# Table and score prologues as hardware loops, and a per-tile wait on the last adjacency scatters

## The chip, the cores and the metric

The kernel runs on one core of one Trainium2 chip. The metric is device time in microseconds (us) of one execution. A core has five engines that run their own instruction streams and meet at semaphores: TensorE (PE; its weight loads are listed as PEld), VectorE (DVE), ScalarE (ACT), GpSimd (POOL) and SyncE (SP). An instruction can wait until a semaphore has reached a value, and can raise one when it ends. DMA queues move data between HBM and the on-chip memory (SBUF); matrix products land in PSUM.

## What is computed

A graph network of four blocks on 3750 nodes with 256 features and 63750 edges sorted by destination. Cut to what matters here:

```
h = relu(layernorm(x))                                    # block 0: relational attention, 8 relations, 4 heads
feat_all = einsum('ni,rhid->rnhd', h, conv_weights)       # table: one row per (node, relation)
el, er = sums of feat_all[type, src] * attn_l, feat_all[type, dst] * attn_r
e = leaky_relu(el + er);  alpha = softmax of e over the edges of one dst
x = x + segment_sum(alpha * feat_all[type, src], dst) + h_bias
x = x + gcn(relu(layernorm(x)))         # block 1: sums over neighbours, softmax over 10 clusters
x = x + gine_mlp(relu(layernorm(x)))    # block 2: sums over neighbours, edge net, 256-1024-1024-256
x = x + sage(relu(layernorm(x)))        # block 3: mean over neighbours, two 256x256 products
```

Blocks 1 to 3 all need sums over neighbours. The kernel builds a count matrix for them once, the adjacency matrix `a_d` in HBM: entry (source, destination) is the number of such edges.

## The kernel before, in words

Nodes stand in 30 tiles of 128 (`NT` = 30), edges in 500 tiles of 128 (`T` = 500).

**Prologue.** Three things go on side by side from about 118 us to 475 us of the span.

- The table. For each node tile t and each quarter q of the relations (120 pairs, `table_part`) TensorE multiplies the transposed features `HT` with the weights `WALL` into PSUM bank 4 + q. ScalarE copies the bank to the staging buffer `STAGE` (line 616) and, after four of them, issues the write of the tile to `feat_d` in HBM (line 623), 30 writes in all. `tab_ps` tells ScalarE that a bank is full, `tab_free` tells TensorE that it is empty.
- The er scores. Edge tiles are handled ten at a time, 50 steps (`IT` = 50) of two halves. TensorE (`er_half`, lines 901 and 902) needs ten register values per step, loaded at line 914. VectorE (`er_step`) makes the one-hot matrices from rows that SP loads, and reduces the products. VectorE runs this as a loop already, as does SP; TensorE and ScalarE are written out.
- The counts. Per step, five edge tiles get the multiplicity of their edges: `counts` of ScalarE for three of them (lines 597 and 602), of VectorE for two; then `values` (line 1445) puts five columns into `VAL` and raises `val_ready`.

GpSimd writes those counts into `a_d` with indirect DMAs, one per edge tile (`scatter`, line 525). It has to wait until the zeros of `a_d` have landed (`a_zero`), then issues the scatters of the first 250 tiles (`SOON`), five for each `val_ready`. It then waits for the end of the er scores (`er_all`) and for the table (`stage_out0`, `stage_out1`), and turns to the gathers.

**Attention loop.** GpSimd gathers the table rows of an edge tile into one of 60 slots of `RING` (`gather`, line 534; 60 is 3 * `NB`). The gather of tile t waits until the sums of tile t - 60 are done: `agg_ps`, which starts at 20 and is raised by TensorE once per edge tile (`gat_sum`, last instruction at line 959). ScalarE scales the rows (line 673), TensorE sums them by destination (lines 957 and 959) and runs the edge net (984, 997), VectorE adds the sums (line 1588). From gather `LEAD` = 85 on, every fourth gather is followed by one scatter of the other tiles (`scatter_late`), whose counts come out of this same loop (`val_batch`). After the last gather come the scatters that are left, up to tile 498 (`TR` = 499).

**After the loop** VectorE and ScalarE finish block 0 and prepare block 1 (`home`; line 1681 writes `Y` and raises the mark `y_ready`). SP waits for all scatters (`a_set`, four semaphores) and for `y_ready`, and only then loads `a_d` for the sums of block 1 (TensorE line 1108). Blocks 1, 2 and 3 follow one after the other.

SP holds the queue of the loads in program order, GpSimd the queue of gathers and scatters, ScalarE the writes of the table.

Of the kernel before, what the change touches and what calls it, by code (L numbers as in the profile page):

```python
# [13 lines left out]
P = 128  # L14
# [4 lines left out]
ACT = mybir.ActivationFunctionType  # L19
AX = mybir.AxisListType.X  # L20
DVE = mybir.EngineType.DVE
PE = mybir.EngineType.PE
# [24 lines left out]
def gnn(nc, x, src, dst, edge_attr, edge_type, conv_w, attn_l, attn_r, h_bias, gcn_w, gcn_b, cluster,  # L47
        eps, ee_w1, ee_b1, ee_w2, ee_b2, w1, b1, g1, be1, w2, b2, g2, be2, w3, b3, bn_g, bn_b,
        gamma, beta, w_l, b_l, w_r, out):
    N, D = x.shape  # L50
    E = src.shape[0]
    R, H, _, DH = conv_w.shape
    RH = R * H
# [4 lines left out]
    NT = -(-N // P)  # L58
    NJ = NT // 2
    NTAIL = N - (NT - 1) * P  # L60
    NPAD = NT * P
    LB, LT = 4, 125
    T = LB * LT
    IT = T // 10
# [5 lines left out]
    RW = D + H  # L70
    NB = 20
# [5 lines left out]
    feat_d = nc.dram_tensor("feat_d", (NPAD, R * RW), F32).ap()  # L77
    h2_d = nc.dram_tensor("h2_d", (NPAD, D), F32).ap()
    AD = 512 + NPAD
    TR = T - 1  # L80
# [8 lines left out]
    with ExitStack() as ctx:  # L89
# [6 lines left out]
        PS = ctx.enter_context(nc.psum_tensor("PS", [P, 8, 512], F32))  # L96
# [7 lines left out]
        BG = sb("BG", [P, 15872])  # L104
# [38 lines left out]
        WALL = ACF[:, 0:4096].rearrange("p (c n) -> p c n", c=2)  # L143
# [93 lines left out]
        SAME0 = SLF[:, 2 * CT * P:5 * CT * P // 2].bitcast(BF16).rearrange("p (k n) -> p k n", k=CT)  # L237
        CA = 3
        DIFF = SA[:, 5688:5688 + CA * P].rearrange("p (k n) -> p k n", k=CA)
        IDENTB = IOTA[:, 0:P // 2].bitcast(BF16)  # L240
        SG = BG[:, 0:2 * NPAD].rearrange("p (c n) -> p c n", c=2)
        VB = OHB[:, 0:1024].rearrange("p (c n) -> p c n", c=2)
# [16 lines left out]
        def s(name):  # L259
            if name not in S:  # L260
                S[name] = sem(name)
            return S[name]
# [70 lines left out]
        def rows(d, t):  # L333
            return d[bass.ds(t * P, P), :]
# [4 lines left out]
        def _(sp):  # L339
# [149 lines left out]
            load(out[(NT - 1) * P:N, :], X[0:NTAIL, NT - 1, :], "out")  # L489
            sp.wait_ge(s("out"), 16 * (NT // 5 + 1))  # L490
            for i in range(2):
                sp.wait_ge(s(f"stage_out{i}"), 16 * NJ)

        @block.gpsimd
        def _(pool):
# [50 lines left out]
            pool.wait_ge(s("dve_mark"), DVE_MARKS["er_all"])  # L546
            pool.wait_ge(s("idx_ready"), 2)
            for i in range(2):
                pool.wait_ge(s(f"stage_out{i}"), 16 * NJ)
            def scatter_late(n):  # L550

                if (n - SOON) % CB == 0:
# [3 lines left out]
            counted = SOON  # L556
            for t in range(T):
                gather(t)
                if t >= LEAD and (t - LEAD) % 4 == 0:
                    scatter_late(counted)  # L560
                    counted += 1
            for n in range(counted, TR):
                scatter_late(n)
            pool.wait_ge(s("l3_d"), 7 * (NJ - 1) + 1)
            pool.memset(SG, 0.0).then_inc(s("acc_zero"), 1)  # L565
# [2 lines left out]
        def _(act):  # L568
# [19 lines left out]
            act.wait_ge(s("small_in"), 16 * 15)  # L588
            act.activation(B1C, B1C, ACT.Relu).then_inc(s("b1_relu"), 1)

            def counts(u):

                if u:
                    act.wait_ge(s("act_counts"), u)
                act.wait_ge(s(f"rows{u % 2}_in1"), 32 * (u // 2 + 1))
                for k in range(CA):
                    last = act.activation(DIFF[:, k, :], KEYR[:, u % 2, k, :], ACT.Abs, scale=-1.0,
                                          bias=KEY0[:, CT * u + k:CT * u + k + 1])
                step(last)
                for k in range(CA):  # L600
                    n = CT * u + k
                    last = act.activation(DIFF[:, k, :], DIFF[:, k, :], ACT.Relu, scale=-1.0, bias=1.0,
                                          accum_out=MULT0[:, n:n + 1])
                last.then_inc(s("act_counts"), 1)

            act.wait_ge(s("elr_done"), 2 * 4)
            counted = 0
            for t in range(NT):
                i = t % 2
                if t >= 2:  # L610
                    act.wait_ge(s(f"stage_out{i}"), 16 * (t // 2))
                act.activation(STAGE[:, i, :, D:RW], ELS[:, t, :].rearrange("p (r h) -> p r h", r=R),
                               ACT.Copy).then_inc(s("tab_el"), 1)
                for q in range(4):
                    act.wait_ge(s("tab_ps"), 4 * t + q + 1)
                    act.activation(STAGE[:, i, 2 * q:2 * q + 2, 0:D], PS[:, 4 + q, :].rearrange("p (r n) -> p r n", r=2),
                                   ACT.Copy).then_inc(s("tab_free"), 1)
                    while counted < IT and 4 * NT * (counted - 1) <= (4 * t + q) * IT:
                        counts(counted)
                        counted += 1  # L620
                act.wait_ge(s("tab_free"), 4 * t + 8)
                act.wait_ge(s("tab_el"), t + 1)
                act.dma_start(rows(feat_d, t), STAGE[:, i, :, :].rearrange("p r n -> p (r n)")).then_inc(s(f"stage_out{i}"), 16)

            for i in range(2):
                act.wait_ge(s(f"stage_out{i}"), 16 * NJ)
            act.wait_ge(s("cont_ready"), 1)
            act.activation(SUMS[:, :, :].rearrange("p a n -> p (a n)"), bc(EPSC[:, 0:1], [P, 5 * AW]), ACT.Copy,
                           scale=0.0).then_inc(s("acc_zero"), 1)
# [210 lines left out]
        def _(pe):  # L840
# [44 lines left out]
                last = pe.matmul(PS[:, 6, 0:K], CSR[:, c, :], GW[:, c, :], start=(c == 0), stop=(c == 1))  # L885
            last.then_inc(s("pe_mark"), 1)

            def table_part(t, q):
                pe.wait_ge(s("tab_free"), 4 * t + q + 1)
                for c in range(2):  # L890
                    last = pe.matmul(PS[:, 4 + q, :], HT[:, c, t * P:(t + 1) * P], WALL[:, c, q * 512:(q + 1) * 512],  # L891
                                     start=(c == 0), stop=(c == 1))
                last.then_inc(s("tab_ps"), 1)

            def er_half(u, h, qs):
                pe.wait_ge(s("oht_ready"), 2 * u + h + 5)
                pe.wait_ge(s("er_done"), 2 * u + h + 1)
                for k in range(5):
                    o = PS[:, h, k * 3 * RH:(k + 1) * 3 * RH]
                    q = qs[5 * h + k]  # L900
                    pe.matmul(o, OHT[:, h, 0, k * P:(k + 1) * P], ERB[:, bass.ds(q, 3 * RH)], start=True, stop=False)
                    last = pe.matmul(o, OHT[:, h, 1, k * P:(k + 1) * P], ERB[:, bass.ds(q + 3 * RH, 3 * RH)],
                                     start=False, stop=True)
                last.then_inc(s("er_ps"), 1)

            pe.wait_ge(s("dve_mark"), DVE_MARKS["base_row"])
            pe.matmul(PS[:, 3, 0:T], ONES[0:1, :], BROW, start=True, stop=True).then_inc(s("pe_mark"), 1)
            halves = 0
            for n in range(4 * NT):
                table_part(n // 4, n % 4)  # L910
                if halves * 4 * NT <= n * 2 * IT:
                    u, h = halves // 2, halves % 2
                    if h == 0:
                        _, qs = nc.values_load_multi_w_load_instructions(
                            QR[:, 10 * u:10 * u + 10], engines=[PE], min_val=0, max_val=(NT - 1) * 3 * RH,
                            skip_runtime_bounds_check_because="clamped to the last node tile when it was computed")
                    er_half(u, h, qs)
                    halves += 1
            assert halves == 2 * IT

            def soft_turn(b):
                pe.wait_ge(s("e_in"), b + 1)
# [369 lines left out]
        def _(dve):  # L1292
# [140 lines left out]
            def counts(u, b):  # L1433

                for k in range(CA, CT):
                    n = bass.ds(CT * u + k, 1)
                    last = ts(SAME0[:, k, :], KEYR[:, b, k, :], KEY0[:, n], 0.0, ALU.is_equal, ALU.add,
                              accum_out=MULT0[:, n])
                step(last)

            def values(u):

                v = bass.ds(CT * u, CT)
                dve.wait_ge(s("act_counts"), u + 1)
                cp(VAL[:, v], MULT0[:, v]).then_inc(s("val_ready"), 1)

            def er_step(u, following=None):
# [525 lines left out]
```

## Time and profile before

| what | value |
|---|---|
| median of 3 runs | 3196.53 us (3194.02 to 3200.34) |
| the profiled execution | 3193.89 us, span of the instructions 3192.1 us |
| busy: PE, DVE, ACT, POOL | 2826.7, 1826.8, 1345.0, 1020.0 us of the span |
| mean granted TensorE clock | 0.932 |
| instructions | 48300 |
| POOL in tenths, slices of 80 us | `3177777777677767775000000000000000000000` |
| PE in tenths | `1789965999999999983879999799999999999998` |

The span is the time from the first to the last instruction of the profiled execution. Each digit of the last two rows is the busy share of one of 40 equal slices, in tenths. GpSimd is busy from slice 2 to 18 and hardly at all afterwards, TensorE is near full except around slices 5 and 17 to 20. A timeline row reads: start in us, duration in us, engine, line, operation, output <- input, shape, count, and in brackets the idle time of the engine just before it with what ended that time; "issue" means that nothing in the profile shows a cause.

### The profile page before, as it was taken

The numbers are of one execution on the slowest core, as the hardware profiler recorded it, in microseconds if no ns is written. First come the engines' busy times: TensorE is split into PE (matmuls) and PEld (weight loads), VectorE is DVE, ScalarE is ACT, GpSimd is POOL, SyncE is SP. The second block draws the span as 40 slices with busy tenths as digits, with TensorE's granted clock in tenths as the row PEclk, the third lists the DMA queues.
The fourth block names the chain that finished last, engine by engine and source line by source line (L and its number), as shares of the span: only waits on it lengthen the run. The fifth ranks groups of instructions, "written<-read, shape, count | busy, mean of one in ns | idle before, by whom it ended". The sixth has DMA issues, their size and how long they took to land.

```text
span 3192.1 us, 48300 instructions
## 1 busy us (share of the span) xinstructions
PE 2826.7 (89%) x14984; PEld 1864.2 (58%) x14984; DVE 1826.8 (57%) x5022; ACT 1345.0 (42%) x4115; POOL 1020.0 (32%) x1048
## 2 busy tenths in 40 slices
PE   1789965999999999983879999799999999999998
PEld 1544435998999898873234444455555555545446
DVE  6577773888788877775044433255555555513334
ACT  1255554887888788852004000144444444300000
POOL 3177777777677767775000000000000000000000
PEclk6599986999999999975969999899999999999999
DMA  8977754433333333210934333300000000132232
GB/s 238 401 208 215 213 154 114 111 100 95 94 96 94 96 93 98 51 53 3 329 117 125 103 101 96 106 7 3 7 5 5 7 5 5 41 100 70 84 102 78
DMA packets 245035, 320.91 MB, mean 101 GB/s; under 512 B 121468, under 2 KB 162085, under 8 KB 240741
## 3 DMA queue, kind: packets, MB, share of 16 engines
q1 hardware_dynamic: 191412, 182.34, 20.4%
q0 software_dynamic: 49104, 104.11, 11.2%
q10 hardware_dynamic: 4320, 31.95, 2.6%
q8 instruction: 108, 1.77, 0.2%
q14 instruction: 91, 0.74, 0.1%
HBM read 240.69 MB, written 77.59 MB: 100 GB/s over the span
## 4 chain that ended last, share of the span: by engine, by line
PE 56%; POOL 13%; DVE 10%; issue 7%; ACT 5%; DMA 4%; DVEq 3%; another core or an unknown queue 0%; SPq 0%; POOLq 0%
PE PS L1173 17%; PE PS L1018 15%; POOL a_d L525 12%; PE PS L959 5%; PE PS L984 5%; PE PS L997 5%; PE PS L842 3%; DMA BG<-a_d 3%; ACT BG L673 2%; DVE BG L1724 2%; DVEq L1603 2%; ACT SL L756 1%; POOL BG L534 1%; DVE AL L1811 1%; PE PS L1141 1%
## 5 line engine op out<-in xcount | busy, mean ns | idle before, releaser
L534 POOL DMA_INDIRECT BG<-feat_d,IDXST x500 | 488.9, 978 | 203.5 <-issue 115.5
L525 POOL DMA_INDIRECT a_d<-VAL,IDXS x499 | 495.9, 994 | 173.4 <-issue 153.9
L1173 PE MATMUL PS<-BG,SL 128*128 128x512 f32 (+1 forms) x1440 | 534.8, 527 | 12.2 <-ACT SL L756 12.2
L673 ACT ACTIVATE BG<-BG,SL 128x64 f32<-128x64 f32 x2000 | 513.5, 337 | 0.0
L1588 DVE TENSOR_TENSOR SUMS<-SUMS,PS 128x640 f32 x500 | 409.0, 818 | 166.2 <-PE PS L959 150.1
L1173 PEld LDWEIGHTS PS<-BG,SL 128*128 128x128 f32 x1440 | 273.9, 193 | 250.6 <-issue 222.4
L565 POOL MEMSET BG<- 128x7680 f32 x1 | 6.5, 6499 | 1294.9 <-DVE MV L1855 1294.9
L959 PE MATMUL PS<-OHB,BG 128*128 128x128 f32 x2000 | 332.6, 289 | 0.0
L997 PE MATMUL PS<-OHB,X 128*128 128x128 f32 x2000 | 313.1, 279 | 1.7 <-DVEq L1566 1.7
L997 PEld LDWEIGHTS PS<-OHB,X 128*128 128x128 f32 x2000 | 283.4, 193 | 14.1 <-issue 1.8
L984 PE MATMUL PS<-W1A,X 65*128 65x256 f32 x1000 | 271.0, 394 | 3.0 <-ACT X L647 0.9
L959 PEld LDWEIGHTS PS<-OHB,BG 128*128 128x128 f32 x2000 | 265.0, 193 | 0.2
L743 ACT ACTIVATE SM<-SM,EPSC 128x1 f32<-128x1 f32 x60 | 17.7, 295 | 540.9 <-DVE SM L1816 540.9
L891 PE MATMUL PS<-SUMS,BG 128*128 128x512 f32 x480 | 237.8, 626 | 0.0
L1018 PE MATMUL PS<-AL,BG 128*128 128x512 bf16 (+1 forms) x924 | 194.8, 370 | 3.9 <-ACT BG L722 2.6
L654 ACT ACTIVATE X<-PS 128x512 f32<-128x512 f32 x250 | 148.9, 595 | 115.6 <-PE PS L984 114.4
L1018 PE MATMUL PS<-AL,SUMS 128*128 128x512 bf16 (+1 forms) x912 | 188.7, 364 | 2.8 <-DVE X L1927 2.8
L984 PEld LDWEIGHTS PS<-W1A,X 65*128 65x128 f32 x1000 | 172.1, 192 | 32.2 <-ACT X L647 15.1
L756 ACT ACTIVATE SL<-PS,COL 128x128 f32<-128x128 f32 x480 | 174.1, 476 | 26.0 <-PE PS L842 25.9
L842 PE MATMUL PS<-IDENT,X 128*128 128x128 f32 (+3 forms) x600 | 131.6, 268 | 57.5 <-DVE X L1507 18.6
L1724 DVE TENSOR_TENSOR SUMS<-SUMS,OHB 128x2 f32 x499 | 81.6, 163 | 159.2 <-issue 93.9
L1724 DVE TENSOR_TENSOR BG<-BG,OHB 128x2 f32 x499 | 81.4, 163 | 144.6 <-issue 86.1
(301 smaller groups left out, 4119.6 us busy)
## 6 DMA issues: line engine op xcount, KB each, us to landing
BG<-a_d SPq DMA_DIRECT2D x171, 256.0 KB, 4.3
AL<-a_d SPq DMA_DIRECT2D x137, 256.0 KB, 2.6
a_d<-BG POOLq DMA_DIRECT2D x30, 1088.0 KB, 40.6
feat_d<-SUMS ACTq DMA_DIRECT2D x30, 1040.0 KB
BG<-rel_d SPq DMA_DIRECT2D x100, 160.0 KB
SL<-key_d SPq DMA_DIRECT2D x50, 320.0 KB
X<-in_edge_attr_dram SPq DMA_DIRECT2D x124, 128.0 KB
SUMS<-a_d SPq DMA_DIRECT2D x52, 256.0 KB, 2.6
```

What stands on the lines that cost most here:

```text
L525: pool.indirect_dma_start(a_d.rearrange("n (w o) -> (n w) o", o=1), bass.IndirectOffsetOnAxis(ap=IDXS[:, t:t + 1], axis=0), VAL[:, t:t + 1 ...
L534: pool.indirect_dma_start(RING[:, t // NB % 3, t % NB, :], None, feat_d.rearrange("n (r d) -> (n r) d", r=R), bass.IndirectOffsetOnAxis(ap ...
L673: last = act.activation(m, m, ACT.Copy, scale=EXT[:, b % 2, k, 1 + q:2 + q])
L842: return pe.transpose(out_ap, in_ap, IDENT[0:k, 0:k])
L891: last = pe.matmul(PS[:, 4 + q, :], HT[:, c, t * P:(t + 1) * P], WALL[:, c, q * 512:(q + 1) * 512], start=(c == 0), stop=(c == 1))
L959: last = pe.matmul(at[:, (c + 1) * P:(c + 2) * P], RING[:, b % 3, k, c * P:(c + 1) * P], OH[:, k % 10, :], start=True, stop=True)
L984: last = pe.matmul(EDGE_HIDDEN[:, k * D:(k + 1) * D], EAT[v % 2][:, 2 * q + k, :], W1A[:, :], start=True, stop=True)
L997: pe.matmul(SUM_AT[n % 3][:, (3 + c) * P:(4 + c) * P], HM[v % 2][:, k, c * P:(c + 1) * P], OH[:, n % 10, :], start=True, stop=True)
L1018: last = pe.matmul(PS[:, 4 * (g % 2) + 2 * c + o // 512, 0:m], lhs(t, part)[:, c * P:(c + 1) * P], rhs[:, o:o + m], start=(t == 0 and part ...
L1173: last = pe.matmul(PS[:, to + q, 0:width], lhs[:, i, c, :], w[:, c, q * width:(q + 1) * width], start=(c == 0), stop=(c == kc - 1))
L1588: add = tt(a, a, SUM_AT[n % 3].rearrange("p (a n) -> p a n", a=5), ALU.add)
L1724: step(tt(a, a, held[:, :, n:n + 1], ALU.add))
```

## The change

TensorE's part of the prologue becomes a loop of 10 trips over three node tiles and five steps, ScalarE's a loop of 5 trips over six node tiles and ten steps. [...] Several semaphores get an offset so that each wait has a positive value. The counts of ScalarE stand 1.2 table quarters later than before.

On GpSimd the scatters between the gathers stand three gathers later (behind gather 88, 92, ... and not 85, 89, ...), which makes 103 of them in place of 104. Of the scatters behind the last gather, now 146 in place of 145, number i (from 0) waits until the sums of edge tile number 442 + i, counted from 1, are done, and from the 59th on until all 500 are.

```
@@ HTS = ER[:, 0:3 * D].rearrange("p (i c n) -> p i c n", i=3, c=2)        # new
@@ gpsimd
             for t in range(T):
                 gather(t)
-                if t >= LEAD and (t - LEAD) % 4 == 0:
+                if t >= LEAD and (t - LEAD + 1) * 1 // 4 > (t - LEAD) * 1 // 4:
                     scatter_late(counted)
                     counted += 1
-            for n in range(counted, TR):
+            for i, n in enumerate(range(counted, TR)):
+                pool.wait_ge(s("agg_ps"), 20 + min(T - 3 * NB + 2 + i, T))
                 scatter_late(n)
@@ scalar
             act.wait_ge(s("elr_done"), 2 * 4)
-            for t in range(NT):
-                ...
-                    while counted < IT and 4 * NT * (counted - 1) <= (4 * t + q) * IT:
-                        counts(counted)
+            act.wait_ge(s("dve_mark"), DVE_MARKS["er_parts"])
             for i in range(2):
-                act.wait_ge(s(f"stage_out{i}"), 16 * NJ)
+                act.activation(HTS[:, i, :, :], HT[:, :, i * P:(i + 1) * P], ACT.Copy).then_inc(s("tab_el"), 1)
+                act.sem_inc(s(f"stage_out{i}"), 16)
+            with act.Fori(0, NT // 6) as w:
+                step.enter(w, 10)
+                counted = 0
+                for j in range(6):
+                    t, i = 6 * w + j, j % 2
+                    for c in range(2):
+                        last = act.activation(HTS[:, (j + 2) % 3, c, :], BG[:, bass.ds(c * NPAD + (t + 2) * P, P)], ACT.Copy)
+                    last.then_inc(s("tab_el"), 1)
+                    act.wait_ge(s(f"stage_out{i}"), 16 * (3 * w + j // 2 + 1))
+                    ...
+                        while counted < 10 and 24 * counted <= 10 * (4 * j + q) + 12:
+                            counts(w, counted)
+                            counted += 1
@@ tensor
-            def table_part(t, q):
+            def table_part(t, i, q):
                 pe.wait_ge(s("tab_free"), 4 * t + q + 1)
+                if q == 0:
+                    pe.wait_ge(s("tab_el"), 2 * t + 1)
                 for c in range(2):
-                    last = pe.matmul(PS[:, 4 + q, :], HT[:, c, t * P:(t + 1) * P], WALL[:, c, q * 512:(q + 1) * 512],
+                    last = pe.matmul(PS[:, 4 + q, :], HTS[:, i, c, :], WALL[:, c, q * 512:(q + 1) * 512],
                                      start=(c == 0), stop=(c == 1))
-            for n in range(4 * NT):
-                table_part(n // 4, n % 4)
-                if halves * 4 * NT <= n * 2 * IT:
+            with pe.Fori(0, NT // 3) as w:
+                halves = 0
+                for n in range(12):
+                    table_part(3 * w + n // 4, n // 4, n % 4)
+                    if halves * 12 <= n * 10:
+                        ...
@@ vector, values(u)
-                dve.wait_ge(s("act_counts"), u + 1)
+                dve.wait_ge(s("act_counts"), u + 2)
```

The end of GpSimd's stream of gathers (L534 before, L535 now) and scatters (L525 before, L526 now) before, with what each instruction waits for; `x12` stands for twelve alike, and further groups of thirteen stand between these rows and the last gather:

```order
L525 DMA a_d<-VAL,IDXS 16711680x1 [waits val_batch]
L525 DMA a_d<-VAL,IDXS 16711680x1 x12
L525 DMA a_d<-VAL,IDXS 16711680x1 [waits val_batch]
L525 DMA a_d<-VAL,IDXS 16711680x1
L565 MEMSET BG 128x7680 [waits l3_d]
```

And now:

```order
L526 DMA a_d<-VAL,IDXS 16711680x1 [waits val_batch,agg_ps]
L526 DMA a_d<-VAL,IDXS 16711680x1 [waits agg_ps] x12
L526 DMA a_d<-VAL,IDXS 16711680x1 [waits val_batch,agg_ps]
L526 DMA a_d<-VAL,IDXS 16711680x1 [waits agg_ps]
L567 MEMSET BG 128x7680 [waits l3_d]
```

Nothing moved here; each scatter behind the last gather got a wait for TensorE's count of summed tiles.

TensorE in the prologue before: a table quarter (L891), then the register load (L914) and the first products of an er half (L901, L902):

```order
L891 MATMUL PS<-SUMS,BG 128x512 [waits tab_free]
L891 MATMUL PS<-SUMS,BG 128x512
L914 TENSOR_LOAD BG
L901 ISA [waits er_done,oht_ready]
L901 MATMUL PS<-BG,SUMS 128x96
```

The same place now (L911 is the table quarter, L936 the load, L921 the product):

```order
L909 ISA [waits tab_free]
L911 MATMUL PS<-SUMS,BG 128x512 [waits tab_el]
L911 MATMUL PS<-SUMS,BG 128x512
L936 ISA
L936 TENSOR_LOAD BG
L916 ISA
L917 REGISTER_ALU [waits oht_ready]
L921 ISA [waits er_done]
L921 MATMUL PS<-BG,SUMS 128x96
```

The order of the work is the same; register instructions (ISA, REGISTER_ALU) that work out semaphore values and addresses have come between.

## Rows read from the trace of the kernel before

**Rows 1.** Page, chain that ended last: shares of the span by engine.

```profile
PE 56%; POOL 13%; DVE 10%; issue 7%; ACT 5%; DMA 4%; DVEq 3%; another core or an unknown queue 0%; SPq 0%; POOLq 0%
```

**Rows 2.** Chain of waits, end of the scatters: start us, us, what.

```profile
1494.05 19.87 DMA a_d<-VAL,IDXS
...
1514.08 4.44 DMA BG<-a_d
...
1518.65 5.46 PE PS L1108 x14
```

**Rows 3.** Waits of 1490 to 1520 us: waiter <- releaser: total, times, longest.

```profile
PE PS L1108 <- DMA BG<-a_d: 49.0, 1, 49.0
```

**Rows 4.** Timeline of VectorE: the instruction that raises `y_ready`.

```profile
1470.22 0.47 DVE L1681 TENSOR_TENSOR BG<-BG,DG 128x300 f32<-128x300 f32 x1
```

**Rows 5.** Timeline of GpSimd: last gather; first, 58th and last scatter behind it.

```profile
1304.73 0.95 POOL L534 DMA_INDIRECT BG<-feat_d,IDXST  x1 [0.30 <-issue]
1305.98 1.34 POOL L525 DMA_INDIRECT a_d<-VAL,IDXS  x1 [0.30 <-issue]
...
1379.10 0.96 POOL L525 DMA_INDIRECT a_d<-VAL,IDXS  x1 [0.30 <-issue]
...
1494.05 0.95 POOL L525 DMA_INDIRECT a_d<-VAL,IDXS  x1 [0.30 <-issue]
```

**Rows 6.** Line 1588, 1304.7 to 1403 us: count, ns min/median/max, first and last start.

```profile
L1588 DVE TENSOR_TENSOR SUMS<-SUMS,PS x61: 792/821/824, 1304.2 to 1401.9; 128x640 f32 x61
```

**Rows 7.** Two stretches: length, busy us (count) of PE, PEld, DVE, ACT, POOL; clock.

```profile
1304.00:1402.00 98.00, 94.40 (x707) 88.08 (x706) 68.71 (x119) 82.95 (x294) 74.53 (x78) 1.00 0.14 31
1200.00:1298.00 98.00, 93.57 (x697) 86.92 (x697) 70.78 (x145) 80.50 (x289) 68.52 (x71) 1.00 0.38 97
```

**Rows 8.** Line 534, whole span: what ended GpSimd's idle time before a gather (us, times).

```profile
  issue: 115.5, 377
  PE PS L959: 88.0, 123
```

**Rows 9.** Timelines of the prologue on GpSimd, VectorE and ScalarE.

```profile
152.18 1.03 POOL L525 DMA_INDIRECT a_d<-VAL,IDXS  x1 [18.84 <-DMA a_d<-BG]
...
183.19 0.17 DVE L1445 CAST VAL<-BG  x1 [0.26 <-DVE SL L1437]
...
184.14 0.96 POOL L525 DMA_INDIRECT a_d<-VAL,IDXS  x1 [0.30 <-issue]
...
452.14 0.17 DVE L1445 CAST VAL<-BG 128x5 bf16<-128x5 f32 x1
453.71 0.33 ACTq L623 DMA_DIRECT2D feat_d<-SUMS  x1
...
469.09 0.96 POOL L525 DMA_INDIRECT a_d<-VAL,IDXS  x1 [0.31 <-issue]
...
475.41 0.99 POOL L534 DMA_INDIRECT BG<-feat_d,IDXST  x1 [0.30 <-issue]
```

**Rows 10.** Waits of 155 to 445 us, as in rows 3.

```profile
ACT BG L597 <- DMA SL<-key_d: 87.3, 37, 4.5
POOL a_d L525 <- issue: 71.3, 225, 3.0
...
DVE OHB L1451 <- PE PS L902: 6.9, 4, 4.4
```

**Rows 11.** Single lines, as in rows 6: register instructions, a loop's branch, ScalarE on 128x128.

```profile
L1588 DVEq FUSED_REGOPS  x57: 46/46/46, 1307.0 to 1401.8; - x57
...
L1226 PEldq COMPARE_BRANCH  x14: 76/208/243, 2092.4 to 2731.3; - x14
...
L597 ACT ACTIVATE BG<-SL,BG x150: 384/387/403, 134.6 to 446.4; 128x128 f32<-128x128 f32 x150
```

**Rows 12.** Instruction queues: packets, MB, share; 155 to 445 us, then 2120 to 2740.

```profile
q8 instruction: 15, 0.25, 0.3%
...
q14 instruction: 1, 0.01, 0.0%
```

More of the change, by code:

```diff
@@ L239, in gnn @@
         DIFF = SA[:, 5688:5688 + CA * P].rearrange("p (k n) -> p k n", k=CA)
+        HTS = ER[:, 0:3 * D].rearrange("p (i c n) -> p i c n", i=3, c=2)
         IDENTB = IOTA[:, 0:P // 2].bitcast(BF16)
@@ L491, in _ @@
             for i in range(2):
-                sp.wait_ge(s(f"stage_out{i}"), 16 * NJ)
+                sp.wait_ge(s(f"stage_out{i}"), 16 * (NJ + 1))
         @block.gpsimd
@@ L548, in _ @@
             for i in range(2):
-                pool.wait_ge(s(f"stage_out{i}"), 16 * NJ)
+                pool.wait_ge(s(f"stage_out{i}"), 16 * (NJ + 1))
             def scatter_late(n):
@@ L589, in _, with counts @@
             act.activation(B1C, B1C, ACT.Relu).then_inc(s("b1_relu"), 1)
[L591 to L595, printed above, removed]
+            def counts(w, r):
+                u, b = 10 * w + r, r % 2
+                act.wait_ge(s("act_counts"), u + 1)
+                act.wait_ge(s(f"rows{b}_in1"), 32 * (5 * w + r // 2 + 1))
                 for k in range(CA):
-                    last = act.activation(DIFF[:, k, :], KEYR[:, u % 2, k, :], ACT.Abs, scale=-1.0,
-                                          bias=KEY0[:, CT * u + k:CT * u + k + 1])
+                    last = act.activation(DIFF[:, k, :], KEYR[:, b, k, :], ACT.Abs, scale=-1.0,
+                                          bias=KEY0[:, bass.ds(CT * u + k, 1)])
@@ L599, in counts @@
                 step(last)
                 for k in range(CA):
-                    n = CT * u + k
                     last = act.activation(DIFF[:, k, :], DIFF[:, k, :], ACT.Relu, scale=-1.0, bias=1.0,
-                                          accum_out=MULT0[:, n:n + 1])
+                                          accum_out=MULT0[:, bass.ds(CT * u + k, 1)])
                 last.then_inc(s("act_counts"), 1)
             act.wait_ge(s("elr_done"), 2 * 4)
-            counted = 0
-            for t in range(NT):
[L609 to L617, printed above, removed]
-                    while counted < IT and 4 * NT * (counted - 1) <= (4 * t + q) * IT:
-                        counts(counted)
[L620 to L623, printed above, removed]
@@ L625, in _ @@
-            for i in range(2):
-                act.wait_ge(s(f"stage_out{i}"), 16 * NJ)
+            act.wait_ge(s("dve_mark"), DVE_MARKS["er_parts"])
+            for i in range(2):
+                act.activation(HTS[:, i, :, :], HT[:, :, i * P:(i + 1) * P], ACT.Copy).then_inc(s("tab_el"), 1)
+                act.sem_inc(s(f"stage_out{i}"), 16)
+            act.wait_ge(s("tab_el"), 2)
+            act.sem_inc(s("tab_el"), 1)
+            act.sem_inc(s("act_counts"), 1)
+            assert NT % 6 == 0 and IT * 6 == NT * 10
@@ new lines, in _ @@
+            with act.Fori(0, NT // 6) as w:
[7 more added lines that the diff above has]
+                    act.wait_ge(s(f"stage_out{i}"), 16 * (3 * w + j // 2 + 1))
+                    act.activation(STAGE[:, i, :, D:RW],
+                                   ELS[:, bass.ds(t, 1), :].rearrange("p o (r h) -> p (o r) h", r=R),
+                                   ACT.Copy).then_inc(s("tab_el"), 1)
+                    for q in range(4):
+                        act.wait_ge(s("tab_ps"), 4 * t + q + 1)
+                        act.activation(STAGE[:, i, 2 * q:2 * q + 2, 0:D],
+                                       PS[:, 4 + q, :].rearrange("p (r n) -> p r n", r=2),
+                                       ACT.Copy).then_inc(s("tab_free"), 1)
+                        while counted < 10 and 24 * counted <= 10 * (4 * j + q) + 12:
+                            counts(w, counted)
+                            counted += 1
+                    act.wait_ge(s("tab_free"), 4 * t + 8)
+                    act.wait_ge(s("tab_el"), 2 * t + 5)
+                    act.dma_start(rows(feat_d, t),
+                                  STAGE[:, i, :, :].rearrange("p r n -> p (r n)")).then_inc(s(f"stage_out{i}"), 16)
+                assert counted == 10
+                step.leave(NT // 6)
@@ L627, in _ @@
+            for i in range(2):
+                act.wait_ge(s(f"stage_out{i}"), 16 * (NJ + 1))
             act.wait_ge(s("cont_ready"), 1)
@@ L907, in _ @@
             pe.matmul(PS[:, 3, 0:T], ONES[0:1, :], BROW, start=True, stop=True).then_inc(s("pe_mark"), 1)
-            halves = 0
-            for n in range(4 * NT):
-                table_part(n // 4, n % 4)
-                if halves * 4 * NT <= n * 2 * IT:
[L912 to L919, printed above, removed]
+            assert NT % 3 == 0 and IT * 3 == NT * 5
+            with pe.Fori(0, NT // 3) as w:
[3 more added lines that the diff above has]
+                    if halves * 12 <= n * 10:
+                        u, h = 5 * w + halves // 2, halves % 2
+                        if h == 0:
+                            _, qs = nc.values_load_multi_w_load_instructions(
+                                QR[:, bass.ds(10 * u, 10)], engines=[PE], min_val=0, max_val=(NT - 1) * 3 * RH,
+                                skip_runtime_bounds_check_because="clamped to the last node tile when it was computed")
+                        er_half(u, h, qs)
+                        halves += 1
+                assert halves == 10
             def soft_turn(b):
```

## The prediction, written before the changed kernel ran

> **What bounds the kernel now.** I read the chain of waits first. Over the span it is TensorE's, with 13% on GpSimd [rows 1]; these 13% are not spread out but stand in two places where nothing but indirect DMAs is in the chain. The first is the prologue, from 152.18 us to the first gather at 475.41 [rows 9]. The second is the end of the attention loop: the last scatter is issued at 1494.05, takes 19.87 us to land, the load of the finished matrix follows and TensorE starts block 1 at 1518.65 [rows 2].
>
> Then I asked in each place what ends last. At the second TensorE has been idle for 49.0 us when that load lands [rows 3]. SP waits for the scatters and for `y_ready`, and that mark was raised at 1470.22 + 0.47, 43 us before the scatters had landed [rows 4]. So each us by which the last scatter is issued later is a us of the kernel, with no cover.
>
> Why are scatters so late? GpSimd issues the last gather at 1304.73, then 145 scatters from 1305.98 to 1494.05 [rows 5], about 1.3 us each. TensorE is not done with the loop meanwhile: of VectorE's 500 additions of line 1588, one per edge tile, 61 start in the stretch that opens at 1304.2, the last at 1401.9 [rows 6]. The first of them is that of tile 440 (500 - 61 + 1), counted from 1, which is also the tile for which the last gather had to wait. So GpSimd stands exactly the full ring of 60 tiles ahead, and for the next 97.7 us it issues scatters at 1.27 us while TensorE needs 97.7 / 60 = 1.63 us for a tile.
>
> In the prologue GpSimd is not kept waiting once the zeros have landed: the idle time before a scatter is the 0.30 us that it has everywhere [rows 9], but for one pause of 3.0 us that shows no cause [rows 10]. Its 250 scatters fill the stretch. Two things must be ready for it. `VAL` has only 184.14 - 183.19 = 0.95 us to spare at the sixth step (u = 5), the least of all 50, and 469.09 - 452.14 = 16.95 us at the last (u = 49). The last write of the table is issued at 453.71, 21.7 us ahead of the first gather, with its landing inside [rows 9].
>
> **The change part by part.**
>
> Waits of the tail. Scatter i, counted from 0, waits for tile 442 + i. Tile 440 is summed at about 1304.1 and a tile takes 1.63 us, so scatter 0 may go at 1307.4. Scatter 58 may go once tile 500 is summed, just ahead of the addition at 1401.9; before, it started one scatter behind the row of 1379.10, at 1380.4. Behind it there are 87 more in the new kernel (146 in all), which wait for nothing. The last 87 intervals of the kernel before run from 1379.10 to 1494.05, 114.95 us [rows 5], and hold the slower ones too. New last scatter: 1401.9 + 114.95 = 1516.85. Old: 1494.05. Cost 22.8 us. One of the 146 is the scatter that the loop gave up; its 1.27 us is in this figure. Queued behind the waits there is nothing but these scatters, and for them waits SP. The landing of 19.87 us follows as before.
>
> Can the slower pace give something back? In the 98 us of the tail TensorE is busy 94.40 us, and in an equal stretch with gathers and only a fifth of the operations as scatters 93.57 us [rows 7]. Back-to-back scatters do not hold it up. At most the 3.6 us that are missing come back, and then every paced scatter moves with them; I take 0, the bound is -3.6.
>
> The three gathers' shift. Over the loop GpSimd needs 5 operations of 1.27 us for 4 tiles, 6.3 us, and it is held up by TensorE 123 times, 88.0 us [rows 8]. Moved scatters fall into these pauses: 0.
>
> The loop on TensorE. The products are the same in the same order. New are register instructions: per step of two halves 2.4 for the quarters' waits, 0.6 for the second wait of a tile, 1 for the load's address, 4 for the halves' waits, 8 in all, and 10 branches. One costs 46 ns [rows 11], so 0.37 us per step, 18.4 us over 50 steps, if none of it hides; a branch 0.2 us [rows 11], 2 us in all. What hides it is that VectorE paces the scores: it waits for TensorE's er products four times in 290 us [rows 10], and that TensorE works behind a queue. If all were exposed, the `VAL` of step u would come 0.37u us later, or 0.37 more for u = 5 with its six steps: 2.2 against a spare time of 0.95 there, and 18.1 against 16.95 at u = 49. At both ends GpSimd would be held up by 1.2 us, and what is lost once stays. Between them the spare time is up to 3 us less than a straight line gives, since GpSimd's pause of 3.0 us lies there: bounds 0 and +4. I take +1, near the two ends that rows show. If the cover of 16.95 us at the end went too, each further us would be paid in full.
>
> The wait for `tab_el`. TensorE needs for tile t + 2 what ScalarE copies at the start of tile t; it can't be further ahead than four quarters because of `tab_free`. 0.
>
> ScalarE. 62 new copies, the pairs at 128x128; the nearest row for that size is 0.387 us [rows 11], which makes 24 us in 340, and some 138 register instructions a trip of six tiles, at 46 ns 6.3 us of the 66 us that a trip may take. It waits for rows of keys alone 87.3 us in 290 [rows 10], so there is room: two copies and a trip's sixth of register time are 1.8 us per tile against a wait of 87.3 / 290 x 11 = 3.3 us per tile. Counts that stand 1.2 quarters later come about 3.1 us later (a step of 6.11 us has 2.4 quarters), where ScalarE is waiting for the keys anyway. I take 0, bounds 0 and +3 with the same thin cover at step 5.
>
> Fewer instructions to fetch. The prologue fetches 15 packets for the large instruction queue [rows 12]; these will nearly go. I see no wait in the chain that they end: GpSimd, which is the chain, has its own stream. Bounds -3 (one pause of GpSimd in the prologue that shows no cause) and 0; I take 0.
>
> The Trainium skill speaks against loops: "Runtime: NRT & Kernel Launch", section "Instruction fetch mechanics", says that a taken branch to a place outside the pages that are held makes the engine fetch before it goes on. What the trace has on it: the loop of block 2 on TensorE branches back in 76 to 243 ns [rows 11], and for 620 us of it the view lists one packet on q14 and none on q8 [rows 12]. By that row the rule does not bite; it stands among the rivals.
>
> Sum: 22.8 + 1 = 23.8. The profiled execution took 3193.89, which gives 3217.7. It was 2.6 us below the median of the runs; the same distance above would be 3220.3. I say 3219.
>
> **Rivals.**
>
> A, the forecast: the tail's waits cost 22.8 us, the prologue 0 to 4. 3215 to 3223.
>
> B, the prologue becomes TensorE's or ScalarE's. The loops stretch a step from (452.14 - 183.19) / 44 = 6.11 us beyond GpSimd's 5 x 1.27 = 6.35, GpSimd waits for `VAL` again and again and the first gather comes late. For it: 0.95 us of spare time at step 5. Against it: 17 us at the end [rows 9]. If each of TensorE's ten trips lost what GpSimd lost in its pause, 3.0 us [rows 10], 30 us are lost, less 17 of cover: 13 more than A, 3232. The Trainium skill's sentence on branches names one way to such a loss, a fetch at each trip's start.
>
> C, the waits are met already, and it ends not slower. If in the new kernel GpSimd and not TensorE held the loop back, tile 442 + i would be summed before scatter i is reached, and only the one scatter more is paid: 3193.9 + 1.3 + 1 = 3196.2, or 3199 on the runs' level, no change. It decides at scatter 58: tile 500 would have to be summed by 1380 and not 1401.9, at 1.27 us per tile and not 1.63. For it: with a scatter behind every fourth gather GpSimd needs 6.3 / 4 = 1.59 us for a tile, near TensorE's 1.63. Against it: GpSimd is the full ring ahead, and TensorE is busy 96% of the stretch [rows 7].
>
> D, the prologue pays. GpSimd's start at 152.18 hangs on the landing of the zeros, with which the table's writes compete, and it has one pause of 3 us; and a start earlier by as much again would make 6 us: 3213. For it: fewer fetches while the zeros land. Against it: nothing in the rows ties them together.
>
> **How the numbers follow.** A 0.73, B 0.14, D 0.08, C 0.05. A change of 0.2% is 6.4 us, about what can be told from none here. Slower: A, B and D, 0.95, less 0.02 for what none of these names, 0.93. Within 0.2%: C's larger part and half of that, 0.04. Faster 0.03. The range takes in D's 3213 with the 3.6 us that TensorE's gaps might give back and the lower level of the profiled run, 3210, and of B all but its end, 3230.
>
> **What would show it.** In the profile after: 146 scatters behind the last gather, the first 59 at 1.6 us with TensorE as releaser, the other 87 at 1.27 to 1.6; the last one issued 87 intervals behind the last tile; TensorE idle for 72 us in place of 49.0 at the start of block 1; the first gather between 475 and 480 us; no more stretch between step and step of TensorE's loop trips than 0.3 us. The forecast is wrong if scatters in the tail are released by "issue" only (C), if the first gather comes later than 482 us (B), or if tiles of the last 60 come faster than 1.55 us.

## The result, and the profile after

| | kernel before | changed kernel |
|---|---|---|
| median | 3195.55 us (8 runs, 3191.87 to 3200.34) | 3234.91 us (7 runs, 3226.12 to 3239.06) |
| profiled execution, its span | 3193.89, 3192.1 us | 3225.33, 3223.5 us |

The ratio is 1.012, 95% interval 1.0108 to 1.0132: the change costs 39.4 us. The forecast of 3219 has the direction right and is 16 us short, and 3234.91 lies outside its range, 3210 to 3230. The profiled execution is the lowest of the changed kernel's, 9.6 us below its median, so its trace shows less of the loss than a usual run has; the experiments below find why.

From the page of the changed kernel, the busy tenths of TensorE and GpSimd in 40 slices, and the chain's shares by engine:

```profile
PE   1788975999999999983678999799999999999998
POOL 3077777776666667567000000000000000000000
PE 60%; DVE 13%; issue 7%; ACT 6%; POOL 5%; DMA 4%; DVEq 3%; SPq 1%; ACTq 0%; POOLq 0%
```

GpSimd's last busy slice is fuller than before (7 where it was 5), and so its work ends later; TensorE's dip that starts with slice 17 is deeper (8, 3, 6, 7, 8 where it was 8, 3, 8, 7, 9). GpSimd's share of the chain is smaller than in [rows 1], for two reasons: the paced scatters count as TensorE's, and in the prologue the chain no longer stays on GpSimd but runs over TensorE, ScalarE and VectorE up to GpSimd's late waits for `VAL`. It is the two places of the prediction that have to be looked at.

The tail first. These are GpSimd's rows in the timeline of the changed kernel at the last gather, around the 59th scatter behind it, and at the last (columns as in [rows 9]):

```profile
1311.33 0.94 POOL L535 DMA_INDIRECT BG<-feat_d,IDXST  x1 [0.31 <-PE PS L981]
1314.21 0.97 POOL L526 DMA_INDIRECT a_d<-VAL,IDXS  x1 [1.94 <-PE PS L981]
...
1408.74 0.96 POOL L526 DMA_INDIRECT a_d<-VAL,IDXS  x1 [0.31 <-PE PS L981]
1410.00 0.96 POOL L526 DMA_INDIRECT a_d<-VAL,IDXS  x1 [0.30 <-issue]
...
1525.27 0.96 POOL L526 DMA_INDIRECT a_d<-VAL,IDXS  x1 [0.31 <-issue]
```

Up to 1408.74 TensorE releases the scatters, one per 1.65 us; from 1410.00, the 59th, nothing does, and 87 intervals follow at 1.33 us. The last scatter is issued 213.9 us behind the last gather; it was 189.3 in [rows 5]. So the tail has 24.6 us more, counted from the last gather. TensorE pays them at the start of block 1, as its row of the waits between 1400 and 1560 us shows (us in total, times, longest), against 49.0 in [rows 3]:

```profile
PE PS L1130 <- DMA BG<-a_d: 73.8, 2, 73.5
```

The rest was lost before the first gather, which starts at 481.83 and not at 475.41 [rows 9]: 3.7 us of it ahead of the first scatter (155.85 and 152.18), 2.8 us between the two. The waits of the prologue, 155 to 480 us, have rows that the kernel before did not have [rows 10]:

```profile
ACT BG L622 <- issue: 24.8, 4, 6.4
DVE VAL L1467 <- ACT BG L603: 22.8, 4, 6.2
POOL a_d L526 <- DVE VAL L1467: 9.7, 7, 5.0
```

ScalarE stood still four times, for 6.2 us each, with nothing in the profile to release it; VectorE, which needs ScalarE's counts before it can write `VAL`, waited for them four times, 5.7 us each; GpSimd waited for `VAL`. Line 622 is the first instruction of a trip of ScalarE's loop, and the loop has four branches back. ScalarE's timeline around the first of them, with the branch itself at 203.81:

```profile
203.37 0.34 ACTq L638 DMA_DIRECT2D feat_d<-SUMS  x1
209.44 0.51 ACT L622 ACTIVATE BG<-BG 128x128 f32 x2 [6.32 <-issue]
```

In the window from the branch to the next instruction of ScalarE's, 203.8 to 209.3 us, the view of the DMA queues has one instruction packet of 8192 bytes, which starts 3.9 us behind the branch:

```profile
q14 instruction: 1, 0.01, 0.4%
```

The chain of work that ended last has all four pauses in it, 5.46, 5.18, 5.51 and 5.23 us; here the first and the last (start us, us):

```profile
203.86 5.46 issue
...
408.18 5.23 issue
```

TensorE's ten branches took 0.1 to 0.25 us each, with no instruction packet near them.

### The profile page after: what moved, and what is told of

Same layout as the page of the kernel before. It is cut to its first block, busy times and chain, and to the rows that moved or that the text cites. A ratio compares the mean times of both kernels' runs of the same rounds, so it can differ in the third digit from the quotient of the medians.

```text
span 3223.5 us, 49380 instructions
## 1 busy us (share of the span) xinstructions
PE 2837.1 (88%) x14984; PEld 1866.5 (58%) x14985; DVE 1824.8 (57%) x5022; ACT 1354.4 (42%) x4177; POOL 1008.4 (31%) x1048
## 4 chain that ended last, share of the span: by engine, by line
PE 60%; DVE 13%; issue 7%; ACT 6%; POOL 5%; DMA 4%; DVEq 3%; SPq 1%; ACTq 0%; POOLq 0%
PE PS L1195 16%; PE PS L1040 15%; PE PS L1006 6%; PE PS L981 6%; PE PS L1019 5%; POOL a_d L526 4%; PE PS L860 4%; ACT BG L691 3%; DMA BG<-a_d 2%; DVE BG L1746 2%; DVEq L1625 2%; PE PS L911 2%; ACT SL L774 1%; POOL BG L535 1%; DVE AL L1833 1%
## 5 line engine op out<-in xcount | busy, mean ns | idle before, releaser
L526 POOL DMA_INDIRECT a_d<-VAL,IDXS x499 | 490.4, 983 | 206.2 <-issue 138.1
L535 POOL DMA_INDIRECT BG<-feat_d,IDXST x500 | 482.9, 966 | 212.8 <-issue 114.3
L911 PE MATMUL PS<-SUMS,BG 128*128 128x512 f32 x480 | 248.3, 649 | 0.0
```

What stands on the lines that cost most here:

```text
L526: pool.indirect_dma_start(a_d.rearrange("n (w o) -> (n w) o", o=1), bass.IndirectOffsetOnAxis(ap=IDXS[:, t:t + 1], axis=0), VAL[:, t:t + 1 ...
L535: pool.indirect_dma_start(RING[:, t // NB % 3, t % NB, :], None, feat_d.rearrange("n (r d) -> (n r) d", r=R), bass.IndirectOffsetOnAxis(ap ...
L911: last = pe.matmul(PS[:, 4 + q, :], HTS[:, i, c, :], WALL[:, c, q * 512:(q + 1) * 512], start=(c == 0), stop=(c == 1))
```

## Experiments

The theory, F: the tail costs what the sum said, and ScalarE's loop fetches its first instructions anew at each trip, 5 to 6 us each time, which GpSimd feels through `VAL`. The rivals: T, the tail costs more in a usual run than in the profiled one; P, TensorE's register instructions and branches carry the prologue's loss. All comparisons are with runs of the kernel before on the same chip.

### The parts apart

**tail_only**: the kernel before with these lines of GpSimd.

```diff
-                if t >= LEAD and (t - LEAD) % 4 == 0:
+                if t >= LEAD and (t - LEAD + 1) * 1 // 4 > (t - LEAD) * 1 // 4:
-            for n in range(counted, TR):
+            for i, n in enumerate(range(counted, TR)):
+                pool.wait_ge(s("agg_ps"), 20 + min(T - 3 * NB + 2 + i, T))
```

> The kernel before with GpSimd's side of the change alone: scatters three gathers later and the waits behind the last gather. All theories expect the same place: 58 intervals of 1.27 us become 1.6 us. Theory F (ScalarE's loop pays a fetch at each trip, the tail costs what the sum said): last scatter 24 us later, +24 us, 3219 to 3221. Rival T (the waits of the tail cost more in a typical run than in the profiled one, and explain what the change lies above the forecast): +30 to +39 us. TensorE idle at the start of block 1: 73 us in place of 49.0.

Measured: 3218.64 us against 3194.26, ratio 1.0081 (1.0067 to 1.0094), +24.4 us. T falls.

**loops_only**: the changed kernel with GpSimd's lines as before. It keeps the two loops and ScalarE's copies of each node tile into the three fixed slots `HTS`, from which TensorE's products now read.

> The changed kernel with GpSimd's side as it was before, so the two loops and ScalarE's copies alone. Theory F: +7 to +15 us over the kernel before, with the first gather 6 to 14 us later than 475.4 and four pauses of 5 to 6 us of ScalarE behind its branch. Rival T: +1 to +2 us.

Measured: 3208.99 against 3194.26, ratio 1.0049 (1.0035 to 1.0062), +14.7 us. The two parts add up: 24.4 + 14.7 = 39.1, and the whole is 39.4. ScalarE's branches are followed by 5.65, 5.47, 5.19 and 5.13 us.

**pe_loop_only** and **act_loop_only**: from loops_only, one loop written out each.

```diff
-            with act.Fori(0, NT // 6) as w:        # pe_loop_only
+            for w in range(NT // 6):
-            with pe.Fori(0, NT // 3) as w:         # act_loop_only
+            for w in range(NT // 3):
```

> As the run before (loops without the tail), but ScalarE's five trips are written out, with the same copies and the same place of the counts; TensorE keeps its loop. Theory F: the four pauses of ScalarE go and with them most of the cost, +0 to +4 us, first gather at 475 to 479. Rival P (TensorE's register instructions and the ten branches carry the cost): +7 to +15 us, first gather at 482 or later.

> As loops without the tail, but TensorE's ten trips are written out (its products still read the three fixed slots); ScalarE keeps its loop. Theory F: the cost stays, +5 to +15 us, the four pauses of 5 to 6 us stay. Rival P: +0 to +3 us.

Measured: TensorE's loop alone 3194.33, ratio 1.0004 (0.9995 to 1.0013), nothing. ScalarE's loop alone 3206.17, ratio 1.0036 (1.0023 to 1.0050), +11.9 us. Put on top of TensorE's loop it costs 14.7 us (loops_only and pe_loop_only). P falls. The waits of the two between 155 and 490 us; first with ScalarE's loop alone:

```profile
ACT BG L621 <- issue: 25.7, 4, 6.4
DVE VAL L1466 <- ACT BG L602: 21.3, 4, 6.0
POOL a_d L526 <- DVE VAL L1466: 15.6, 10, 4.3
```

and with TensorE's loop alone, where VectorE's wait for ScalarE is a single short one and GpSimd has no wait for `VAL` at all:

```profile
DVE VAL L1464 <- ACT BG L602: 0.3, 1, 0.3
```

How much of a pause arrives at GpSimd is the spare time of `VAL`: how long before its scatters it is written. In loops_only it is 3.2 us at the sixth step and 3.8 at u = 9; then comes the first pause. VectorE's write of the next `VAL`:

```profile
220.46 0.17 DVE L1466 CAST VAL<-BG  x1 [5.78 <-ACT BG L602]
```

and GpSimd's scatter that it releases, behind one that waited for nothing:

```profile
217.87 0.96 POOL L526 DMA_INDIRECT a_d<-VAL,IDXS  x1 [0.30 <-issue]
220.91 0.95 POOL L526 DMA_INDIRECT a_d<-VAL,IDXS  x1 [2.07 <-DVE VAL L1466]
```

2.07 - 0.30 = 1.8 us are lost, and the spare time is down to 0.45 us. Ten steps win back only 0.5 to 1.5 us of it, so the other three pauses, at u = 20, 30 and 40, cost 4.1 to 4.6 us each: some 15 us together. The way from first scatter to first gather is 333.2 us against 323.2 in [rows 9], 10 longer and not 15, since two losses of the kernel before are missing in this trace, the pause of 3.0 us [rows 10] and one scatter of 3.88 us at 462.38 where others take 0.96. What stands ahead of the first scatter isn't in this way: with the loops it starts at 154.5 to 156.6 us (ten profiles), without at 152.2 to 154.6 (four). If that is an effect of the loops and not chance, it is some 2 us, within the interval of pe_loop_only.

This also explains most of why the profiled execution of the changed kernel was a low one. Its `VAL` happened to have 10.9 us to spare at the sixth step where loops_only has 3.2; VectorE's wait for TensorE's er products near 170 us, 4.2 and 2.0 us in loops_only, is missing there. That took in the first two pauses (spare time 6.5 at u = 10, 2.1 at 20) and part of the third (0.45 at 30): GpSimd lost 7.6 us to `VAL` and not 15, and its way from first scatter to first gather is 326.0 us.

**change_act_written_out**: the whole change, but with ScalarE's trips written out.

> The whole change but one thing: ScalarE's five trips are written out. It keeps TensorE's loop, ScalarE's copies, the place of the counts and the waits behind the last gather. If the four pauses are all that the forecast missed, its sum holds here: +23 to +26 us over the kernel before, 3217 to 3221, with the first gather 322 to 325 us behind the first scatter. If something else in the combination costs (the parts not adding up), +30 us or more.

Measured: 3217.17 against 3194.30, ratio 1.0071 (1.0058 to 1.0085), +22.9 us (16.5 less than the whole change), 322.6 us from first scatter to first gather. Without ScalarE's loop the forecast's sum, 3217.7, stands.

### Is it the branch or the length of the body?

A trip of ScalarE's loop has 289 instructions in the trace. With `CA`, the number of edge tiles per step that ScalarE counts, one or two lower, VectorE takes them over, and the body has 189 or 239.

```diff
-        CA = 3
+        CA = 2        # body_ca2; 1 in body_ca1
```

> As loops without the tail, but ScalarE counts two of the five edge tiles of a step and VectorE three (CA = 2), so that a trip of ScalarE's loop has some 50 instructions fewer than 289. Theory F (the pause behind the branch is a fetch of the loop's start, which the held instructions no longer contain): the pause becomes shorter or rarer only if the shorter body fits, so either 5.4 us with a fetch packet in each pause, or under 0.5 us with none; packet and pause go together. Rival R (each taken branch of ScalarE costs 5 us whatever the body): 5.4 us in every trip without tie to a packet.

> The same with one edge tile on ScalarE and four on VectorE (CA = 1), some 100 instructions fewer than 289. Theory F: if any, this body fits: pauses under 0.5 us and no fetch packets between the first trip's and the last's. Rival R: four pauses of 5.4 us. VectorE has more to do per step, by some 0.6 us, so the time of the whole says nothing here; the pauses do.

| ScalarE's trip | next instruction after the four branches | packets on q14, 210 to 480 us |
|---|---|---|
| 289 instructions (loops_only) | 5.65, 5.47, 5.19, 5.13 us | 22 |
| 239 (body_ca2) | 0.26, 0.24, 0.23, 0.23 us | 3 |
| 189 (body_ca1) | 0.26, 0.24, 0.23, 0.23 us | 2 |

The last column is this row of the view of the queues, of loops_only and of body_ca2 (packets, MB, share):

```profile
q14 instruction: 22, 0.18, 0.2%
```

```profile
q14 instruction: 3, 0.02, 0.0%
```

So the branch is cheap and the pause belongs to the length: a body of 289 instructions is fetched again in each trip, one of 239 is kept. Where between the two the limit lies, and whether the body's place in the code moves it, was not tried. In time, body_ca2 is 3196.10 against 3193.05, ratio 1.0008 (0.9999 to 1.0018): 12 of the 14.7 us are gone. body_ca1 is at 3204.42, ratio 1.0046 (1.0029 to 1.0064), without pauses: VectorE's longer step now sets the pace. ScalarE's timeline in body_ca2 at its first branch, at 213.19, for comparison:

```profile
213.58 0.51 ACT L621 ACTIVATE BG<-BG 128x128 f32 x2 [1.07 <-issue]
```

**third_loops_ca2** (the name misleads: it is body_ca2 once more, on another chip).

> The loops with two counts on ScalarE once more, one look on another chip: pauses of ScalarE behind its branch under 0.3 us, no fetch packets in them; first gather 325 to 327 us behind the first scatter (the kernel before: 323).

Measured in one run: the same pauses of 0.23 to 0.26 us, 325.5 us from first scatter to first gather. The 2 to 3 us over the kernel before go with VectorE's third count; that it makes them is likely but was not separated.

**pe_body_long**: does TensorE have such a limit further out? From pe_loop_only, two trips of fifteen node tiles.

```diff
-            with pe.Fori(0, NT // 3) as w:
+            with pe.Fori(0, NT // 15) as w:
-                for n in range(12):
+                for n in range(60):
```

> As the TensorE loop alone, but with two trips of fifteen node tiles instead of ten of three: a trip has some 2200 instructions instead of 443. Theory F: where the body is longer than what TensorE's side holds, its one branch back is followed by a pause of some us with packets of the large instruction queue in it; with 443 instructions there is none. Rival R: the branch takes 0.2 us as in the short body.

Measured: the first of its two branches, behind 2207 instructions, takes 3.3 us, with two packets of q8 between 302 and 310 us; this is its row (ns: least, median, most), the other being the loop's end:

```profile
L926 PEldq COMPARE_BRANCH  x2: 76/1692/3308, 302.2 to 463.8; - x2
```

```profile
q8 instruction: 2, 0.03, 1.5%
```

With 443 instructions per trip there was neither. The spare time of `VAL` falls from 4.8 us at u = 25 to 0.45 at u = 26, where GpSimd waits 1.65 us instead of 0.30: most of the one pause finds cover. The single run, 3194.77 us, can't show a cost of 1 or 2 us.

### What the scatters cost, and a version that is faster than both

The waits of block 1 say that in the kernel before, too, scatters come last, 43 us behind `y_ready` [rows 4]. GpSimd has 88.0 us of waiting for TensorE inside the loop [rows 8]. So scatters belong into the loop, not behind it.

**third_gather**: one line of the kernel before.

```diff
-                if t >= LEAD and (t - LEAD) % 4 == 0:
+                if t >= LEAD and (t - LEAD) % 3 == 0:
```

> The kernel before with a scatter behind every third gather instead of every fourth, no loops and no added waits: 139 scatters inside the attention loop instead of 104, 110 behind the last gather instead of 145. If the scatters are the only thing that block 1 waits for (the theory): last scatter 35 x 1.3 = 45 us earlier, less what the fuller loop adds (4 operations for 3 tiles are 1.69 us per tile against 1.78 us that a tile takes), block 1 starts when y_ready is raised at 1471 or up to 8 us behind it: -35 to -43 us. Rival G (GpSimd then holds up the loop): -10 us or less, with the last gather later by the missing part.

Measured: 3147.37 against 3193.05, ratio 0.9865 (0.9848 to 0.9881), -45.7 us, somewhat more than the 35 to 43 expected. The last gather is at 1305.26, 0.5 us later than before; 111 scatters stand behind it, the last one at 1446.76. TensorE at the start of block 1:

```profile
1474.10 1.86 PE L1108 MATMUL PS<-BG 128*30 128x512 bf16 x4 [3.99 <-DMA BG<-a_d]
```

49.0 us of waiting became 3.99, and SP's first load starts at 1471.21, behind the `y_ready` of 1470.65 + 0.47. Inside the loop GpSimd waits 46.0 us for TensorE instead of 88.0: the 42 us are filled with the scatters that moved, and the loop is not longer for it. Rival G falls.

**third_with_tail_waits**: the same, with the change's waits behind the last gather.

> A scatter behind every third gather, and the waits of the change on the 111 scatters behind the last gather. If the cost of the waits is the scatters that stand behind the 59th (the theory): last scatter = last tile (1403) + 1.2 + 52 intervals of 1.32 = 1473 us instead of 1446.8, and 20 us of landing; block 1 starts near 1497 instead of 1476: +20 us over the run without waits, 3166 to 3169. Rival (the waits cost a fixed 24 us or nothing at all once the scatters have cover): 3171 and more, or 3147 to 3150.

Measured: 3168.90 against 3193.75, ratio 0.9917 (0.9899 to 0.9935); 21.5 us over third_gather (another chip; 20.8 if each is taken against its own kernel before). Last scatter at 1469.33 (expected 1473), TensorE waits 21.4 us where it waited 3.99, and the first load of block 1 starts at 1487.50 and not at 1471.21. So 16.3 of the 21.5 us come from what stands behind the 59th scatter. The sum had the place and the total right, but by more delay there than came; the other 5 to 6 us stand behind the first load.

**third_and_short_loops**: third_gather with both loops and `CA` = 2.

> A scatter behind every third gather together with both loops in their form that fits (two counts on ScalarE), no added waits. Theory F: the loops cost 0 to +4 us over the run with every third gather alone (3147.4), since nothing of them reaches GpSimd: 3147 to 3152. Rival (prologue loops cost some us in any form, and their cost shows fully once the end of the attention loop no longer waits for scatters): 3155 and more.

Measured: 3157.22 against 3193.75, ratio 0.9885 (0.9867 to 0.9902); 9.8 us over third_gather (9.2 in the same way): more than the 0 to 4 us expected, and inside the rival's range. In the profiled executions the first gather is 5.0 us later, of which 3.0 lie ahead of the first scatter, the first load of block 1 6.1 us later (1477.33 and 1471.21), and the rest behind it another 4.5 us longer. That last part is the same code in all kernels here and varies by itself: from the first load of block 1 to the end it takes 1673.6 us in third_gather, 1679.6 in third_with_tail_waits and 1675.4 to 1680.8 in the other profiles, with a mean granted TensorE clock of 0.966 behind the first product of block 1 in the shortest and 0.963 in the longest. So these 4.5 us, and the 5 to 6 of the run before, need no cause in the change; the 5 to 6 us ahead of the first load are the loops' and VectorE's third count's, which were not separated here.

## Why the forecast fell short

- **The tail, 22.8 us: right.** It measured 24.4 in tail_only. The 59th scatter starts 1.2 us behind the last addition (1410.00 and 1408.81), where the sum let them start together; that is nearly all the difference.
- **Slower pace gives back 0, three gathers' shift 0: right.** The 500 additions end 97.5 us behind the last gather, 97.1 before.
- **TensorE's loop, +1 within 0 to 4: right,** 0.1 measured (-1.6 to +4.2). `VAL` keeps 10.0 us of spare time at u = 49 where it had 16.95, so at most 7 of the 18.4 us of register instructions came through to VectorE, and GpSimd waited for none of it.
- **ScalarE, 0 within 0 to 3: this is the step that failed.** Its working counted copies and register instructions and left out the branch; it priced a branch for TensorE alone, at 0.2 us from the loop of block 2 [rows 11]. That row says nothing of ScalarE: TensorE's body there has 334 instructions, more than ScalarE's 289, and is not fetched again (no q8 packet in 620 us, [rows 12]). ScalarE has a loop of its own in block 2, and behind its branches the next instruction comes after 0.24 to 0.28 us, but its body has 68 instructions. ScalarE's copies and later counts cost nothing, as pe_loop_only shows. Its loop, with four pauses of 5 to 6 us behind the branches, cost 11.9 us alone, 14.7 beside TensorE's loop and 16.5 in the whole change.
- **Fewer fetches, 0 within -3 to 0: right for TensorE, and half of the question.** TensorE's packets on q8 went and nothing came of it (pe_loop_only). But q14 had 22 packets between 210 and 480 us in loops_only, where pe_loop_only has 8. Only fetches of straight code that go were counted; for a loop the question is also what each trip adds.
- **The thin cover was read right,** 0.95 us at the sixth step, and named as the thing that decides. The "one pause of 3 us per trip" of rival B, meant for TensorE, was ScalarE's, five to six us and four times, and the last three were paid nearly in full since GpSimd's lead grows by at most 0.2 us per step. B had 0.14; it was right in kind. That its upper end, 3232, is only 3 us short is luck: it took ten pauses of 3 us less 17 us of cover, and there were four longer ones with some 7 us of cover in all.
- The Trainium skill, "Runtime: NRT & Kernel Launch", section "Instruction fetch mechanics", says that a taken branch to a place that is no longer held makes the engine fetch before it goes on. The traces agree: 5.1 to 5.65 us with packets behind branches of the long bodies, 0.2 us without behind the short ones. The prediction put the rule aside by one row, of TensorE's loop of 334 instructions.
- C and D fell: TensorE did release the scatters of the tail, and the prologue won nothing.
- Of what was to show it: 146 scatters, 59 of them paced by TensorE at 1.65 us and 87 at 1.33, TensorE idle for 73.5 us (72 forecast) all came; the first gather at 481.83 missed its 475 to 480, but stayed under the 482 that was to speak for B, as the trace is of a low run; in loops_only it is at 488.78. The test on trips was asked of TensorE alone, where it passed at 0.25 us; on ScalarE it would have failed at 5.5.

## What to carry to other kernels

Before code is turned into a loop, count the instructions of one trip on each engine by itself, and price the branch back from a loop of the same engine and about the same length (334 and 443 instructions were cheap on TensorE, 289 were not on ScalarE); where the trace has none, its price is an open bound and not zero. Look for the pause in the waits as an engine's idle time on the loop's first line with nothing to release it, as many times as there are trips less one. And if a chain's last wait is for work of an engine that idles earlier, move work there: one number in the mix of scatters and gathers gave 45.7 us here.

## Hardware findings not expected

- Instruction packets of q14 are 8192 bytes, and a ScalarE body of 289 instructions was fetched again in every trip (22 packets in 270 us, 8 with the trips written out), one of 239 not (3). The fetch starts 3.6 to 4.1 us behind the branch and the engine goes on 1.5 us later.
- TensorE keeps 443 instructions (branches of 0.1 to 0.25 us) and fetches at a branch back over 2207 (3.3 us, two packets of q8 of 16384 bytes each).
- Two engines in step without a wait: with `CA` = 2 the spare time of `VAL` is 1.6 to 1.7 us at nearly each of the steps from 10 to 44, and both VectorE's and GpSimd's steps are 6.39 us. GpSimd's scatters take 974 ns each, against 965 in pe_loop_only, where its step is 6.34 us without the pause of 3.0. VectorE's step with three counts is not seen alone: it is 6.14 us with two (the kernel before) and 6.70 with four (body_ca1). What ties the two was not tried.
